# A recommendation tower on one core: order of the last packing, of the weight loads and of step 0's chunks

## What was changed

The chunks of step 0 go through TensorE and ScalarE in the alternating order of the later steps. The weights and biases are issued by the sync queue after the dense rows of step 1, which wait for step 0's last transposes, and no longer at the start. The store of step 6's result is issued after the last packing instead of before it. In step 0 VectorE's one-hot pieces and low splits each wait for the one before to be complete.

```diff
-    FIRST_ORDER = (("onehot", 0), ("onehot", 1), ("rows0", 0), ("onehot", 2), ("rows0", 1), ("onehot", 3),
-                   ("rows0", 2), ("rows0", 3), ("onehot", 4), ("rows0", 4))
-    LATER_ORDER = tuple((kind, c) for c in range(5) for kind in ("onehot", "rows0"))
+    FIRST_ORDER = tuple((kind, c) for c in range(5) for kind in ("onehot", "rows0"))
 ...
+            def load_weights():
+                for i in range(W1_PIECES):
+                    sp.dma_start(w1_raw[:, i * W1_CHUNKS:(i + 1) * W1_CHUNKS],
+                                 w1[:, i * W1_CHUNKS:(i + 1) * W1_CHUNKS, :]).then_inc(s_w_in[i], 16)
+                sp.dma_start(w2_raw[:], w2).then_inc(s_w_in[W1_PIECES], 16)
+                sp.dma_start(w3_sb[:], w3).then_inc(s_small_in, 16)
+                sp.dma_start(b1_sb[:], b1).then_inc(s_small_in, 16)
+                sp.dma_start(b2_sb[:], b2).then_inc(s_small_in, 16)
 ...
             load_ids(1, 2)
-            for i in range(W1_PIECES):
-                sp.dma_start(w1_raw[:, i * W1_CHUNKS:(i + 1) * W1_CHUNKS],
-                             w1[:, i * W1_CHUNKS:(i + 1) * W1_CHUNKS, :]).then_inc(s_w_in[i], 16)
-            sp.dma_start(w2_raw[:], w2).then_inc(s_w_in[W1_PIECES], 16)
-            sp.dma_start(w3_sb[:], w3).then_inc(s_small_in, 16)
-            sp.dma_start(b1_sb[:], b1).then_inc(s_small_in, 16)
-            sp.dma_start(b2_sb[:], b2).then_inc(s_small_in, 16)
             for k in range(STEPS):
 ...
                 if more:
                     load_dense(k + 1, 0)
                     load_dense(k + 1, 1)
-                if k:
+                if not k:
+                    load_weights()
+                elif more:
                     store_y(k - 1)
             last_pack(STEPS - 1)
+            store_y(STEPS - 2)
             store_y(STEPS - 1)
 ...
             def split_low(n):
                 dve.wait_ge(s_split_hi, n + 1)
                 wait(dve, s_split_lo, n)
+                if n < NO:
+                    dve.wait_ge(s_onehot, 2 * n + 2 if 2 * n < AHEAD else 2 * n)
 ...
                 wait(dve, s_onehot, piece)
+                if k == 0:
+                    wait(dve, s_split_lo, i if q < AHEAD else i + 1)
                 for r in range(HALF):
```

More of the change, by code:

```diff
@@ L65, in bass_dlrm_tower @@
     VEC_BANKS = 3
-    FIRST_ORDER = (("onehot", 0), ("onehot", 1), ("rows0", 0), ("onehot", 2), ("rows0", 1), ("onehot", 3),
-                   ("rows0", 2), ("rows0", 3), ("onehot", 4), ("rows0", 4))
-    LATER_ORDER = tuple((kind, c) for c in range(5) for kind in ("onehot", "rows0"))
+    FIRST_ORDER = tuple((kind, c) for c in range(5) for kind in ("onehot", "rows0"))
     SECOND_ORDER = tuple(("rows1", c) for c in range(ROWS_CHUNKS))
-    assert sorted(FIRST_ORDER) == sorted(LATER_ORDER)
-    STEP_CHUNKS = len(LATER_ORDER) + len(SECOND_ORDER)
+    STEP_CHUNKS = len(FIRST_ORDER) + len(SECOND_ORDER)
     REST = (("rows1", 0), ("pairs0", 0), ("pairs0", 1), ("pairs0", 2), ("pairs0", 3), ("pairs0", 4), ("pairs0", 5),
@@ L95, in chunk_order @@
     def chunk_order(k):
-        return (FIRST_ORDER if k == 0 else LATER_ORDER) + SECOND_ORDER
+        return FIRST_ORDER + SECOND_ORDER
     def chunk_on_dve(kind, c):
@@ L477, in pair_set @@
                 if u == 0:
-                    last = k * STEP_CHUNKS + (STEP_CHUNKS if t else len(LATER_ORDER)) - 1
+                    last = k * STEP_CHUNKS + (STEP_CHUNKS if t else len(FIRST_ORDER)) - 1
                     pe.wait_ge(s_vec_act, copied_by(False, last))
@@ L544, in _ @@
             for k in range(STEPS):
-                for kind, c in FIRST_ORDER if k == 0 else LATER_ORDER:
+                for kind, c in FIRST_ORDER:
                     if kind == "onehot":
```

## The program it belongs to

```python
e = jnp.stack([tbl_0[ids[:, 0]], ..., tbl_25[ids[:, 25]]], axis=1)   # (2048, 26, 128)
T = jnp.concatenate([r_dense[:, None, :], e], axis=1)
Z = jnp.einsum('bnd,bmd->bnm', T, T)
iu0, iu1 = jnp.triu_indices(27, k=1)
z = Z[:, iu0, iu1]
h = jnp.concatenate([z, r_dense], axis=1)
h = jnp.maximum(h @ W_top1 + b_top1, 0.0)     # 479 -> 512
h = jnp.maximum(h @ W_top2 + b_top2, 0.0)     # 512 -> 256
y = h @ W_top3                                # 256 -> 1
```

## The kernel as it stood

| | |
|---|---|
| median of 3 runs | 411.43 us |
| profiled execution, its own time | 411.99 us |
| its span in the profile | 410.1 us |
| mean granted TensorE clock (1.0 is full speed) | 0.963 |
| TensorE matmul busy | 362.4 us (88%) |
| GpSimd busy | 274.7 us (67%) |
| VectorE busy | 239.1 us (58%) |
| ScalarE busy | 218.7 us (53%) |

### Its profile

One profiled execution on the slowest core, in us unless ns is written; L12 is line 12 of the kernel. 1 busy time (PEld: TensorE's weight loads), 2 busy tenths in 40 slices (PEclk: granted clock), 3 DMA queues, 4 the chain that ended last, 5 costly groups with the idle time before them and its releaser, 6 DMA issues.

```text
span 410.1 us, 8139 instructions
## 1 busy us (share of the span) xinstructions
PE 362.4 (88%) x3072; PEld 348.5 (85%) x3072; DVE 239.1 (58%) x719; ACT 218.7 (53%) x312; POOL 274.7 (67%) x285
## 2 busy tenths in 40 slices
PE   0676859999999999999999999999999999989447
PEld 0575848989899999989999989999999999989346
DVE  0588426876668474856577456847484758653111
ACT  1348624556554656466546655465556564654213
POOL 6767677777777777777777776777777777721020
PEclk9969977999999999999999999999999999999959
DMA  4999892773249922873269524872289325301110
GB/s 113 245 235 175 105 252 61 126 166 82 61 95 155 137 56 60 140 151 93 59 125 153 108 58 101 143 134 55 67 161 123 90 59 119 91 22 35 34 38 2
DMA packets 47839, 43.93 MB, mean 107 GB/s; under 512 B 29305, under 2 KB 40603, under 8 KB 47801
## 3 DMA queue, kind: packets, MB, share of 16 engines
q1 hardware_dynamic: 38809, 25.04, 35.3%
q0 software_dynamic: 8992, 18.37, 17.5%
HBM read 37.84 MB, written 5.55 MB: 106 GB/s over the span
## 4 chain that ended last, share of the span: by engine, by line
PE 78%; DMA 8%; ACT 5%; SPq 4%; issue 3%; POOL 1%; DVE 1%; DVEq 0%; ACTq 0%
PE ps_vec L454 29%; PE ps_pair L487 23%; PE ps_mlp L493 6%; PE ps_vec L472 6%; PE ps_mlp L495 6%; PE ps_mlp L494 6%; DMA tab_lo_raw<-tbl 4%; ACT vecs L589 3%; SPq L317 3%; DMA rows<-tbl,idx 3%; PE ps_mlp L540 2%; POOL rows L416 1%; DVE onehot L694 1%; DMA products<-prods 1%; DMA packed<-products 1%
## 5 line engine op out<-in xcount | busy, mean ns | idle before, releaser
L416 POOL DMA_INDIRECT rows<-tbl,idx x272 | 270.2, 993 | 89.8 <-issue 74.1
L454 PE MATMUL ps_vec<-onehot,tab_hi 125*128 125x256 f32 x576 | 149.0, 296 | 21.5 <-DVE tab_lo L684 14.1
L694 DVE TENSOR_SCALAR onehot<-ids_bc 125x256 fp32r<-125x256 f32 x576 | 148.1, 319 | 25.7 <-ACT ids_bc L579 9.1
L589 ACT ACTIVATE vecs<-ps_vec 128x512 f32<-128x512 f32 (+1 forms) x104 | 106.3, 1133 | 75.8 <-PE ps_vec L454 68.1
L454 PE MATMUL ps_vec<-onehot,tab_lo 125*128 125x256 f32 x576 | 144.3, 288 | 0.0
L454 PEld LDWEIGHTS ps_vec<-onehot,tab_hi 125*128 125x128 f32 x576 | 113.4, 197 | 23.7 <-issue 21.5
L454 PEld LDWEIGHTS ps_vec<-onehot,tab_lo 125*128 125x128 f32 x576 | 113.6, 197 | 0.0
L487 PEld LDWEIGHTS ps_pair<-vecs 128*107 128x107 f32 x1024 | 100.2, 176 | 12.1 <-ACT vecs L589 12.1
L487 PE MATMUL ps_pair<-vecs 128*107 128x104 f32 x1024 | 103.5, 261 | 7.0 <-ACT vecs L589 7.0
L710 DVE COPY prods<-ps_pair 107x416 f32<-107x416 f32 x64 | 37.9, 592 | 86.4 <-PE ps_pair L487 86.3
L597 ACT ACTIVATE prods<-ps_pair 107x416 f32<-107x416 f32 x64 | 33.3, 520 | 41.1 <-PE ps_pair L487 36.0
(11 more groups left out here) (36 smaller groups left out, 229.9 us busy)
## 6 DMA issues: line engine op xcount, KB each, us to landing
ids_bc<-ids_onehot SPq DMA_DIRECT2D x24, 384.0 KB, 9.4
products<-prods SPq DMA_DIRECT2D x30, 169.0 KB
rows<-tbl,idx POOLq DMA_INDIRECT x272
tab_lo_raw<-tbl SPq DMA_DIRECT2D x9, 448.0 KB
dense_in<-dense SPq DMA_DIRECT2D x16, 64.0 KB, 6.8
w_lo_raw<-w SPq DMA_DIRECT2D x4, 256.0 KB, 12.4
packed<-products SPq DMA_DIRECT2D x8, 78.0 KB
w_lo_raw<-w SPq DMA_DIRECT2D x1, 512.0 KB, 12.0
```

Of the source, the lines that this page charges most:

```text
L416: nc.gpsimd.indirect_dma_start(out=rows[:, i % ROW_SLOTS, :], out_offset=None, in_=tables[f], in_offset=bass.IndirectOffsetOnAxis(ap=idx[: ...
L454: mm = nc.tensor.matmul(ps_vec[j % VEC_BANKS][:, (i % 2) * STEP:(i % 2 + 1) * STEP], tab[0:TABLE_PARTS, i, row, :], onehot[0:TABLE_PARTS, ...
L589: nc.scalar.activation(dst, src, ACT.Copy).then_inc(s_vec_act, 1)
L694: mk = nc.vector.tensor_scalar(onehot[0:TABLE_PARTS, piece % RING, r, :], row_off[0:TABLE_PARTS, i, :], float(half * HALF + r), None, ALU. ...
```

## Timing with the edit

The edit saved 3.1% of the run time.

The changed kernel takes 398.64 us (median of 4 runs, 398.13 to 400.46) against 411.44 us; the ratio is 0.969, with a 95% interval of 0.967 to 0.972. The profiled execution took 398.13 us. The forecast was 392.5 us, with a range up to 398.5.

The account below looks back on a forecast made before the run. TensorE, almost without a gap from 71 to about 384 us, was taken as the bound, leaving only the ends: 411.4 - 10 (tail) - 9 (head) = 392.4 us, predicted as 392.5, range 388.5 to 398.5.

Parts of the forecast that it names:

- the tail: After the last pair products: last product writes start near 375 us instead of 384.98; 10 us won, clock part included.
- the head: Step 0 up to step 1: earlier gathers with weights behind them, last rows near 49 us, not 60.5; 9 us won.
- the change pays only at the two ends: From 71 to about 384 us TensorE runs almost without a gap, so gains come only before and after.
- The tail's chain: End of kernel: first product write to packed products' split takes 8.67 us; started at about 375, split near 384.7; 9 us won.
- TensorE's clock might not drop before the last layers: Before the last layers: TensorE's idle time falls from over 10 us to about 2.5; worth up to 2 us more.
- the weights made the last rows late: Step 0's last gather took 10.54 us to land while DMA engines were 97% busy, much of it weights.
- the earlier transposes let the last gathers go out earlier: Step 0: transposes of chunks 0, 1, 2 come one one-hot chunk earlier, freeing row ring slots for gathers begun at 43.75 us.
- up to 1 us: Step 0: the new waits on VectorE's own pieces may cost up to 1 us of the gain.
- GpSimd's 42.5 us a step with TensorE's 44.6: Each step: GpSimd's gathers at 1.25 us each make 42.5 us, inside TensorE's 44.6.
- the late weights might stall ScalarE in step 1: Step 1: weights landing among gathers and product writes stall ScalarE's queue over 20 us, for 413 us; slower given 0.03.

Follow-up runs that it names:

- the tail alone: The kernel before with only the last packing put ahead of the store of step 6's result; 404.73 us, ratio 0.982.

## Looking back

### Why the time fell by 12.8 us, and why the prediction was too low

The kernel went from 411.4 to 398.6 us. The main cause is the tail, and it is the forecast one: the sync queue no longer waits for step 6's result before it writes the last products. With that edit alone the kernel before went from 412.1 to 404.7 us. The other 5.3 us, by the ratios of these two kernels (0.982 and 0.969), come from step 0. There the three edits do not simply add up. As a share of the kernel before, the changed kernel takes 0.969; with the old order of step 0's chunks put back it takes 0.979, without VectorE's new waits 0.976, and with the weights early again 0.972. The order is the largest of them. The forecast was 392.5 us, 6.1 us too low: two of its terms were too large, the tail by 2.3 us and the head by 2.7 us in the trace.

**That the change pays only at the two ends: right.** From step 1's start to the last pair product the kernel takes 303.1 us, and took 302.9.

**The tail's chain, forecast at 8.67 us from first write to split: the step of the tail that failed.** This is the chain of the last products' writes, their packed reads and ScalarE's split of them. It was read off the kernel before and moved to an earlier time as it stood. But there half of the work was already done: GpSimd had issued its two of the four product writes at 375.29 us, ten microseconds ahead, and the 3.45 us were those of the sync queue's two alone. In the changed kernel the sync queue writes at 368.54 us and GpSimd at 369.16, and it takes 6.67 us; the chain from first write to split is 12.3 us (368.54 to 380.83). With GpSimd's two writes left out (half of the last step's products are then missing) the kernel took 395.7 us instead of 399.1. The tail won 7.7 us of span; 10 were forecast.

**That TensorE's clock might not drop before the last layers, for up to 2 us: half.** The wait ahead of them fell from 10.4 to 3.7 us, yet the granted clock still fell, to 0.66 on the mean from 382 to 387 us. From the first of these matmuls to the next ScalarE step it takes 9.8 us and took 10.75: 1 us. In step 6, where TensorE came straight from pair products, the same work took 8.4 us at a clock of 1.00 (373.97 to 382.41 us of the kernel before). A shorter wait alone does not bring that back: without GpSimd's writes the wait was 1.1 us, and the clock still fell, to 0.72 from 378 to 384 us.

**That the weights made the last rows late: right in part.** The forecast read this off a full DMA stretch, 97% busy, beside a gather that took 10.54 us to land (the last but one of step 0), and the weights were the largest load in it. With the weights late and step 0 in its old order, TensorE's wait for the last rows was down to 0.9 us, from 4.8 with the tail alone, and step 1 started at 67.07 instead of 70.91 us. But the weights early and the new order did as much: a wait of 1.0 us, and step 1 at 66.27 us. (Both kernels have VectorE's new waits too.) In time the order is worth more: the first of these kernels takes 403.4 us, the second 400.4, since with the old order TensorE also waited 3.2 us for rows in later steps (in its slowest run). And the gathers are held back by the id broadcasts of step 1, which the forecast did not have. Between 40 and 46 us, while these move about 0.47 MB, the gathers' queue moves nothing in one profile of the changed kernel and 0.09 MB in another; with the broadcasts cut to 8 partitions it moves 0.34 MB.

**That the earlier transposes let the last gathers go out earlier: right.** The last of step 0 is issued at 47.90 us and was at 51.23. TensorE's 5.1 us of waiting for rows in the head are gone, and so is the low clock that followed: it was 0.50 from 60 to 65 us and is 1.00 now, which takes the pair products there from 8.00 to 6.27 us.

**The head at 9 us: 6.3 in the trace, the step of the head that failed.** What the kernel before lost there was 5.1 us of waiting for rows and 1.7 us of slower pair products, 6.8 us in all, so 9 us was more than the rows could give. The forecast also had the last rows there near 49 us and TensorE going on at once. The last gather is issued only at 47.90 us and TensorE, which does not wait for it, transposes its rows at about 57 us. The chain shows that VectorE's last one-hots, done at 47.0 us, start what binds up to step 1. They were done at 44.8 us before. VectorE takes 3.75 us a field now (39.65 to 43.40 us) against 3.1, since each piece waits for the one before to be complete; the forecast's "up to 1 us" for this was less than half of it. With these waits left out, and the id broadcasts cut to 8 partitions, step 1 started at 62.35 us.

**Yet no kernel without the waits won those 2 us.** Without VectorE's waits the kernel took 402.4 us, not less: each gather cost GpSimd 1.12 us instead of 0.97 from 24 to 45 us, the last rows came at 57.9 us, and the clock fell again. So the waits, which the forecast counted as a cost of up to 1 us, cost the whole kernel nothing; if anything they helped. With the broadcasts cut too it took 400.7 us; step 1 started 2.5 us earlier, and TensorE then waited 4.5 us for rows in later steps. The forecast compared GpSimd's 42.5 us a step with TensorE's 44.6 and called it enough. That leaves 2 us a step to catch up with, and a head that ends earlier draws on it. That this is what held back the second of these kernels is read from its trace; no run with a faster gather was made.

**That the late weights might stall ScalarE in step 1: did not happen.** They were issued from 57.74 us on, and the first split came at 70.71 us straight behind the copies it follows.

### What to carry to other kernels

When a wait is moved to an earlier time, list what else had already been done during it: work of another queue that was hidden behind the wait comes back into the chain. A stretch of full DMA beside a late landing does not say whose packets are ahead of it; read the queues window by window, look for the queue that moves little, and look in a second profile of the same kernel, as the shares can differ widely. And a won start is worth only what the engine with the least slack, here GpSimd's gathers, can follow.

### What the runs showed of the hardware

- Broadcasting rows of 1 KB from DRAM to 128 partitions moved 0.47 MB (about 78 GB/s) from 40 to 46 us, whatever share of the 16 DMA engines it showed: 101.9% in one profile of the changed kernel, 29.5% in another. GpSimd's gathers moved nothing beside it in the first and 0.09 MB in the second, and 0.34 MB with the broadcasts cut to 8 partitions. From 55 to 60 us of the kernel before, with the weights, it was 352 GB/s at a share of 103%.
- Waits put between VectorE's pieces made the whole kernel no slower. Without them, each gather on GpSimd took 15% longer (1.12 against 0.97 us, from 24 to 45 us).
- A wait of 3.3 us for rows was followed by a granted clock of 0.50 (60 to 63 us of the kernel without VectorE's waits). Of two shorter waits at the same place, the one of 0.97 us, with the weights early, was followed by no fall, and the one of 0.87 us, with the old order, by a clock of 0.57 from 60 to 63 us.
